# Branching on the core's number ahead of the first steps on TensorE, ScalarE and VectorE

## The chip, the cores and the metric

The kernel runs as one program on the 8 cores of one Trainium2 chip. Each core works by itself; they exchange nothing while they run. The metric is the time of the slowest of the 8 cores in device microseconds. The even cores (0, 2, 4, 6) have one role in the program, the odd cores (1, 3, 5, 7) another.

## What is computed

One layer: an attention-like block with a gated linear scan and then a feed-forward block with 8-bit weights, each with a residual and a layer norm. The reference, cut to what matters:

```python
B, T, D, S, I = 4, 2048, 2048, 2048, 8192
def attn(x):
    xn = rmsnorm(x) * rms_w
    out_gate = silu(xn @ Wga.T) * (xn @ Wgb.T)
    f = sigmoid(xn @ Wf.T + Wf_b)
    z = (xn @ Wz.T) * sigmoid(xn @ Wzg.T)
    h = linear_scan(f, z)            # h_t = f_t * h_{t-1} + z_t, along T
    return (out_gate * h) @ Wout.T + Wout_b + x
def ffn(x):                          # weights are uint8: (w - 128) * scale
    return (silu(x @ Wg.T) * (x @ Wu.T)) @ Wd.T
x = layernorm(x + attn(x))
x = layernorm(x + ffn(x))
```

## The kernel before

**Split over the cores.** Two cores share one of the four sequences. The even core (role a, `roles[0]`) owns its first 1120 positions, the odd core (role b, `roles[1]`) the other 928. Because the scan runs along the positions, the odd core also computes `f`, `zg`, `z` and the scan for the first 1120 positions, to get the state `carry` from which its own scan starts. So both roles begin with the same work on the same 1120 positions, and this common beginning is written once: `tensor_first`, `scalar_first`, `vector_first`, `gpsimd_first` and `sync_first`. After it the two roles differ, and each engine goes on with `tensor_program(t, R)`, `scalar_program(a, R)` and so on, with R one of the two roles.

**The branch.** Every engine has its own instruction stream. On each of the five engines the stream of before holds the first steps, then a branch, then the even role's whole program, then the odd role's whole program:

```python
        def _(v):
            vector_first(v)
            with v.If((v.partition_id() & 1) == 0):
                vector_program(v, roles[0])
            with v.Else():
                vector_program(v, roles[1])
```

The branch is made of two loads of the core's number into a register (TENSOR_LOAD), a register operation and a compare-and-branch. On an even core the stream goes straight on; on an odd core it jumps over the even role's whole program.

**Units.** The work of TensorE is a list of units, each one 256-column slice of a weight matrix. The first six (f, zg, z for two blocks of positions, u = 0 to 5) are plain products, made in `tensor_first` (L599). From unit 6 on, a unit is made by Strassen's scheme: seven products M5, M2, M3, M4, M1, M6, M7 in this order, each of 16 matmuls of 280 columns (`product`, L737), with sums of weight tiles from VectorE (`wsum`, L1105) and sums of input tiles (`xo_first`).

**Around the seam between the first steps and the role's program.** VectorE scales the input (`first_scale`, L1160 and L1162), empties the last plain unit (`first_out(5)`, L1147 and L1155), makes the input's Strassen sums (`first_sums`, L1169, L1171 and L1173, eight rounds), and then, past the branch, the scan of `z` (L1282), two instructions. In TensorE, M5 and M2 of unit 6 need only the scaled input and the emptied banks. M3 and M4 need the input's sums round by round; by M1 all rounds are done. M6 reuses the PSUM slot of M5, so it waits until the result there has been read out. On an even core unit 6 is a `ga` unit and ScalarE reads it out at once (L1003). On an odd core unit 6 is an `f` unit: ScalarE writes the new gate over `fgate` (L999), which the scan reads, so it first waits for the scan:

```python
                if kind == "f":
                    if j == 0 and R.scans[u] > 0:
                        a.wait_ge(s_scan, R.scans[u])
```

**The start.** SP and GpSimd issue the first transfers (`ones`, `rw`, `sel`, the first weights `raw`, and 16 pieces of the input, `xs`) ahead of their own branch. VectorE begins with the scaling of the first weights (L1130), ScalarE with a table load and a one-column operation (L885) and then squares of the input (L862), TensorE with the first plain unit (L599); all of these wait for transfers.

Of the kernel before, what the change touches and what calls it, by code (L numbers as in the profile page):

```python
# [177 lines left out]
def build_program():  # L178
# [243 lines left out]
    with nc.Block() as block:  # L422
# [218 lines left out]
        def tensor_program(t, R):  # L641
# [125 lines left out]
            def tail_norm():  # L767
                t.wait_ge(s_e, R.two[R.N])
                for half_ in range(2):
                    t.wait_ge(s_rows, half_ + 1)  # L770
                    for i in range(2):
                        ins = t.matmul(ps[:, 5, 16 * half_ + i:16 * half_ + i + 7:2],
                                       st3[:, half_, 128 * i:128 * i + 128], sel[:, :, 0], start=True, stop=True)
                    if len(R.tiles) > 8:
                        ins = t.matmul(ps[:, 5, 16 * half_ + 8:16 * half_ + 9], st3[0:32, half_, 256:384],
                                       sel[0:32, 0, 0:1], start=True, stop=True)
                    ins.then_inc(s_sel, 1)
                for j, (at_, _) in enumerate(R.tiles):
                    if j == 1:
                        t.wait_ge(s_fin, fin_counts(R)[3] - TAIL_STEPS + 1)  # L780
                    if j >= 2:
                        t.wait_ge(s_na, j - 1)
                        t.wait_ge(s_nrm, j - 1)
                    for i in range(KD):
                        ins = t.matmul(ps[:, 4 * (j % 2) + i // 4, 128 * (i % 4):128 * (i % 4) + 128],
                                       R.yfin[:, i, at_:at_ + 128], idn[:], start=True, stop=True)
                    ins.then_inc(s_tp, 1)
# [66 lines left out]
        def scalar_first(a):  # L854
            R = roles[0]

            def first_squares(b, k):
                a.wait_ge(s_xi[8 * b + k], 16)
                for j in range(2):
                    if b or k >= 2:  # L860
                        a.wait_ge(s_stat, 16 * b + 2 * (k - 2) + j + 1)
                    a.activation(sq_first[2 * (k % 2) + j][:], xs[:, b, k, j].rearrange("p h n -> p (h n)"),  # L862
                                 AF.Square).then_inc(s_sq, 1)

            def first_root(b):
                a.wait_ge(s_fin, RMS_STEPS * b + 1)
                a.activation(st_first[b][1][:], st_first[b][0][:], AF.Sqrt).then_inc(s_sqrt, 1)
                for h in range(2):
                    a.wait_ge(s_sel, 4 * b + 2 * h + 2)
                    a.activation(rb_first[:, b, h, :], ps[:, 6, 0:NMAX], AF.Copy).then_inc(s_bc, 1)  # L870

            def first_gate(u):
                for q in range(4):
                    row, h = ((0, 0), (1, 0), (0, 1), (1, 1))[q]
                    lo = h * HMAX + R.block[u] * NMAX
                    a.wait_ge(s_pm, 4 * u + q + 1)
                    src = tm[(4 * u + q) % 8][:]
                    if R.kinds[u][0] == "f":
                        a.activation(fb_[:, row, lo:lo + NMAX], src, AF.Sigmoid,
                                     bias=fbv[:, 8 * row:8 * row + 1]).then_inc(s_pa, 1)  # L880
                    else:
                        a.activation(sg[:, row, lo:lo + NMAX], src, AF.Sigmoid).then_inc(s_pa, 1)

            a.wait_ge(s_ones, 16)
            a.activation(warm[:, 1:2], ones[:, 0:1], AF.Sqrt)  # L885
            for k in range(8):
                first_squares(0, k)
            first_root(0)
            a.activation(warm[:, 2:3], ones[:, 0:1], AF.Sigmoid)
            a.wait_ge(s_const, N_CONST)  # L890
            first_gate(0)
            for k in range(2):
                first_squares(1, k)
            first_gate(1)
            a.activation(warm[:, 4:5], ones[:, 0:1], AF.Sqrt)
            for k in range(2, 8):
                first_squares(1, k)
            first_root(1)
            a.activation(warm[:, 3:4], ones[:, 0:1], AF.Sigmoid)
            first_gate(3)  # L900
            first_gate(4)
# [671 lines left out]
        @block.sync  # L1573
        def _(sy):
            sync_first(sy)
            with sy.If((sy.partition_id() & 1) == 0):
                sync_program(sy, roles[0])
            with sy.Else():
                sync_program(sy, roles[1])
# [8 lines left out]

        @block.tensor
        def _(t):  # L1590
            tensor_first(t)
            with t.If((t.partition_id() & 1) == 0):
                tensor_program(t, roles[0])
            with t.Else():
                tensor_program(t, roles[1])

        @block.scalar
        def _(a):
            scalar_first(a)
            with a.If((a.partition_id() & 1) == 0):  # L1600
                scalar_program(a, roles[0])
            with a.Else():
                scalar_program(a, roles[1])

        @block.vector
        def _(v):
            vector_first(v)
            with v.If((v.partition_id() & 1) == 0):
                vector_program(v, roles[0])
            with v.Else():  # L1610
                vector_program(v, roles[1])

    es.close()
# [93 lines left out]
```

## Time and profile before

| | |
|---|---|
| time, median of 3 runs | 2098.49 us (2095.85 to 2098.9) |
| the profiled execution's own time | 2112.55 us |
| its span (first to last instruction of its slowest core, core 6) | 2110.8 us |
| spans of the 8 cores | 2087.9 to 2110.8 us |
| busy share of the slowest core | TensorE 96%, VectorE 62%, ScalarE 39%, GpSimd 6% |

The time is that of the slowest core, and the difference between the profiled execution's own time and its span, 1.75 us, lies outside of the instructions. TensorE is the engine that is busy nearly all the time, so what its idle stretches are and what ends them matters most. The profile does not count register and branch instructions as busy; where an engine waits for nothing but its own instruction stream, the idle time is put down to "issue". Each row of the trace gives, in square brackets, the idle time of that engine ahead of the row and what ended it. The profile's own page is of core 6, an even core; the odd cores have to be read one by one.

### The profile page before, as it was taken

The numbers are of one execution on the slowest core, as the hardware profiler recorded it, in microseconds if no ns is written. First come the engines' busy times: TensorE is split into PE (matmuls) and PEld (weight loads), VectorE is DVE, ScalarE is ACT, GpSimd is POOL, SyncE is SP. The second block draws the span as 40 slices with busy tenths as digits, with TensorE's granted clock in tenths as the row PEclk, the third lists the DMA queues.
The fourth block names the chain that finished last, engine by engine and source line by source line (L and its number), as shares of the span: only waits on it lengthen the run. The fifth ranks groups of instructions, "written<-read, shape, count | busy, mean of one in ns | idle before, by whom it ended". The sixth has DMA issues, their size and how long they took to land.

```text
span 2110.8 us, 42486 instructions; the slowest of 8 cores (2087.9 to 2110.8 us)
## 1 busy us (share of the span) xinstructions
PE 2026.7 (96%) x16844; PEld 1633.7 (77%) x16844; DVE 1309.8 (62%) x2054; ACT 828.0 (39%) x757; POOL 133.4 (6%) x176
## 2 busy tenths in 40 slices
PE   5899999999999979999999999999999999999994
PEld 3577888888877757888888888888888888888883
DVE  3765666666666586666446666556666555666773
ACT  4221222222223345444444444334444334444442
POOL 1000000000000000000000000220000220000220
PEclk9778999999999979999999999999999999999996
DMA  9333444444446314011341111552111552110435
GB/s 153 62 57 64 81 81 79 83 78 78 79 90 106 76 46 158 31 43 39 128 169 43 41 41 41 197 205 69 41 41 41 189 189 93 41 41 24 168 110 176
DMA packets 38089, 188.56 MB, mean 89 GB/s; under 512 B 5312, under 2 KB 5312, under 8 KB 25600
## 3 DMA queue, kind: packets, MB, share of 16 engines
q0 software_dynamic: 18368, 119.15, 23.7%
q1 hardware_dynamic: 19520, 66.60, 9.6%
q8 instruction: 142, 2.33, 0.5%
q14 instruction: 59, 0.48, 0.1%
HBM read 203.96 MB, written 41.29 MB: 116 GB/s over the span
## 4 chain that ended last, share of the span: by engine, by line
PE 91%; DVE 4%; DMA 2%; issue 1%; ACT 1%; POOL 0%; DVEq 0%; ACTq 0%; POOLq 0%
PE ps L737 86%; PE ps L685 2%; PE ps L599 2%; DMA xs<-x_first 1%; DMA raw<-wo 1%; DVE to_a L1570 0%; DVE wsum L1105 0%; DVE yln_a L1304 0%; DVE tt L1300 0%; DVE tt L1301 0%; DVE xo_first L1169 0%; DVE xo_first L1173 0%; PE ps L759 0%; PE ps L644 0%; PE ps L572 0%
## 5 line engine op out<-in xcount | busy, mean ns | idle before, releaser
L737 PE MATMUL ps<-fo_a,wsum 128*128 128x280 bf16 x4800 | 582.5, 283 | 1.8 <-DVE ho_a L1273 1.8
L737 PEld LDWEIGHTS ps<-fo_a,wsum 128*128 128x128 bf16 x4800 | 469.6, 98 | 104.4 <-issue 2.1
L933 ACT ACTIVATE raw<-wu,off 128x4096 bf16<-128x4096 uint8 x100 | 370.3, 3704 | 171.5 <-PE ps L737 157.8
L1105 DVE TENSOR_TENSOR wsum<-raw 128x1024 bf16<-128x1024 bf16 x685 | 423.0, 682 | 19.8 <-ACT raw L933 11.4
L737 PE MATMUL ps<-xo_first,wsum 128*128 128x280 bf16 x2960 | 374.8, 290 | 5.2 <-DVE og L1391 4.2
L737 PEld LDWEIGHTS ps<-xo_first,wsum 128*128 128x128 bf16 x2960 | 296.6, 100 | 77.5 <-issue 5.8
L737 PE MATMUL ps<-ho_a,wsum 128*128 128x280 bf16 x2560 | 311.0, 283 | 0.0
L737 PEld LDWEIGHTS ps<-ho_a,wsum 128*128 128x128 bf16 x2560 | 249.9, 98 | 55.4 <-issue 1.1
L1052 ACT ACTIVATE t<-ps 128x560 f32<-128x560 f32 x137 | 87.3, 637 | 462.9 <-PE ps L737 462.8
L1426 DVE TENSOR_TENSOR t<-ps,t 128x560 f32<-128x560 f32 x137 | 101.6, 742 | 245.1 <-PE ps L737 244.3
L737 PE MATMUL ps<-fo_a,raw 128*128 128x280 bf16 x1920 | 238.6, 283 | 0.0
L737 PEld LDWEIGHTS ps<-fo_a,raw 128*128 128x128 bf16 x1920 | 187.9, 98 | 40.9
L737 PE MATMUL ps<-xo_first,raw 128*128 128x280 bf16 x1184 | 156.1, 292 | 8.1 <-DVE xo_first L1173 7.1
L1458 DVE TENSOR_TENSOR ev<-ps,t 128x560 f32<-128x560 f32 x105 | 77.9, 742 | 130.6 <-PE ps L737 130.5
L1054 ACT ACTIVATE t<-ps 128x560 f32<-128x560 f32 x137 | 87.3, 637 | 166.4 <-PE ps L737 166.4
L737 PEld LDWEIGHTS ps<-xo_first,raw 128*128 128x128 bf16 x1184 | 118.2, 100 | 40.0 <-issue 11.5
L1373 DVE TENSOR_TENSOR t<-t,t 128x560 f32<-128x560 f32 x137 | 101.1, 738 | 64.5 <-ACT t L1054 64.3
L737 PE MATMUL ps<-ho_a,raw 128*128 128x280 bf16 x1024 | 127.3, 283 | 0.0
L737 PEld LDWEIGHTS ps<-ho_a,raw 128*128 128x128 bf16 x1024 | 100.2, 98 | 21.8
L1477 DVE TENSOR_TENSOR ev<-ps,t 128x560 f32<-128x560 f32 x105 | 77.8, 741 | 57.0 <-PE ps L737 53.0
L566 POOL TENSOR_TENSOR ev<-t,yb 128x560 f32<-128x560 f32 x24 | 32.7, 1362 | 752.7 <-DVE t L1426 752.7
L737 PE MATMUL ps<-go_a,wsum 128*128 128x280 bf16 x640 | 77.8, 283 | 0.0
(184 smaller groups left out, 1462.7 us busy)
## 6 DMA issues: line engine op xcount, KB each, us to landing
y_acc<-yb POOLq DMA_DIRECT2D x24, 1120.0 KB, 4.4
yb<-y_acc POOLq DMA_DIRECT2D x24, 1120.0 KB, 6.0
wu<-wg SPq DMA_DIRECT2D x34, 512.0 KB, 3.6
wu<-wu SPq DMA_DIRECT2D x34, 512.0 KB, 3.4
wu<-wdn SPq DMA_DIRECT2D x32, 512.0 KB, 3.3
raw<-wf POOLq DMA_DIRECT2D x8, 1024.0 KB, 8.1
raw<-wzg POOLq DMA_DIRECT2D x8, 1024.0 KB, 8.8
raw<-wz POOLq DMA_DIRECT2D x8, 1024.0 KB, 8.9
```

Source lines behind the costliest of these rows:

```text
L566: g.tensor_tensor(ev[:, 0, 0:R.H], t5[:, R.so[u] % 2, 0:R.H], yb[slot][:, 3, 0:R.H], ALU.add).then_inc(s_dp, 1)
L599: return t.matmul(ps[:, R.bank(u, q), 0:NMAX], raw[R.raw_slot(u)][:, 2 * r + c, k, :], xs[:, R.block[u], k, c, h, :], start=(k == 0 and c ...
L685: return t.matmul(ps[:, R.bank(u, q), 0:w], raw[slot][:, 2 * r + c, k, :], quarter_operand(R, u, c, h, k), start=(k == 0 and c == 0), stop ...
L737: ins = t.matmul(ps[:, 2 * slot + b, 0:w], lhs, op[:, k, b * w:(b + 1) * w], start=(pos in (M5, M2, M1) and k == 0), stop=(k == 7), skip_g ...
L933: a.activation(raw[i % 2][:].rearrange("p a b c -> p (a b c)"), wu8[i % 2][:].rearrange("p a b c -> p (a b c)"), AF.Identity, bias=off[:, ...
L1052: a.activation(cut(u, t5[:, R.so[u] % 2, 0:H]), psv(u, x), AF.Copy).then_inc(s_t, 1)
L1054: a.activation(cut(u, t2[:, R.so[u] % 2, 0:H]), psv(u, y), AF.Copy).then_inc(s_t, 1)
L1105: v.tensor_tensor(W[:, i], A[:, one], A[:, two], op).then_inc(s_ws, 1)
L1373: v.tensor_tensor(tu, tu, t2[:, R.so[u] % 2, 0:H], ALU.add).then_inc(s_d, 1)
L1426: v.tensor_tensor(cut(u, tu), psv(u, z), cut(u, tu), ALU.subtract).then_inc(s_d, 1)
L1458: v.tensor_tensor(cut(u, ev0), psv(u, x), cut(u, tu), ALU.add).then_inc(s_e, 1)
L1477: v.tensor_tensor(cut(u, ev1), psv(u, y), cut(u, tu), ALU.add).then_inc(s_e, 1)
```

## The change

On TensorE, ScalarE and VectorE the branch moves ahead of the first steps, and the first steps are written into both of its sides. SP and GpSimd are not changed: they still issue the first transfers and branch after them.

```diff
         @block.tensor
         def _(t):
-            tensor_first(t)
             with t.If((t.partition_id() & 1) == 0):
+                tensor_first(t)
                 tensor_program(t, roles[0])
             with t.Else():
+                tensor_first(t)
                 tensor_program(t, roles[1])
...
         @block.vector
         def _(v):
-            vector_first(v)
             with v.If((v.partition_id() & 1) == 0):
+                vector_first(v)
                 vector_program(v, roles[0])
             with v.Else():
+                vector_first(v)
                 vector_program(v, roles[1])
```

The edit of ScalarE is the same. What moves in VectorE's stream at its beginning, where L1130 is the scaling of the first weights:

```order
-L1605 UNCONDITIONAL_BRANCH
+L1607 UNCONDITIONAL_BRANCH
+L1609 TENSOR_LOAD partition_id_ptr
+L1609 TENSOR_LOAD partition_id
+L1609 REGISTER_ALU
+L1609 COMPARE_AND_BRANCH
 L1130 TENSOR_SCALAR raw_43<-raw_43,rw 128x2x128 x16
 L1109 TENSOR_SCALAR stf_0_83<-ps 128x140
```

The two loads of the core's number and the compare-and-branch now stand ahead of everything that VectorE does. At the seam, between the last input sums (L1171, L1173) and the scan (L1282), the same four instructions are gone:

```order
 L1171 TENSOR_TENSOR xo_first<-xo_first 128x560
 L1173 TENSOR_TENSOR xo_first<-xo_first 128x2x560
-L1608 TENSOR_LOAD partition_id_ptr
-L1608 TENSOR_LOAD partition_id
-L1608 REGISTER_ALU
-L1608 COMPARE_AND_BRANCH
 L1282 SCALAR_TENSOR_TENSOR hscan<-fgate,zval 128x1120 x2
 L1105 TENSOR_TENSOR wsum_49<-raw_44 128x1024 x5
```

Now the scan follows the last input sum directly, on both sides of the branch. In TensorE's stream the seam lies between the last plain unit (L599, `raw_45`) and M5 and M2 of unit 6 (L737, `wsum_48`):

```order
 L599 MATMUL ps<-xs,raw_44 128x280 x64
 L599 MATMUL ps<-xs,raw_45 128x280 x64
-L1592 TENSOR_LOAD partition_id_ptr
-L1592 TENSOR_LOAD partition_id
-L1592 REGISTER_ALU
-L1592 COMPARE_AND_BRANCH
 L737 MATMUL ps<-xo_first,wsum_48 128x280 x32
 L737 MATMUL ps<-xo_first,raw_43 128x280 x32
```

M5 of unit 6 now follows the last plain matmul directly. The streams of SP and GpSimd are the same as before.

## Rows read from the trace of the kernel before

**Rows 1.** Spans and mean granted TensorE clock, two cores of each role.

```profile
core 3: 2097.2 us, clock 0.973
core 4: 2093.0 us, clock 0.979
core 5: 2093.7 us, clock 0.976
core 6: 2110.8 us, clock 0.966
```

**Rows 2.** Core 5 (odd) around the seam: start, us, engine, line, work, count [idle before].

```profile
77.78 5.29 PE L599 MATMUL ps<-xs,raw 128*128 128x280 bf16 x43
...
86.05 1.51 DVE L1147 TENSOR_TENSOR tm<-ps,rb_first 128x280 f32<-128x280 f32 x4
...
92.33 6.38 PE L737 MATMUL ps<-xo_first,wsum 128*128 128x280 bf16 x32 [9.26 <-DVE xo_first L1173]
...
101.58 0.73 DVE L1173 TENSOR_TENSOR xo_first<-xo_first 128x1120 bf16<-128x1120 bf16 x1
...
102.45 2.31 PE L737 MATMUL ps<-xo_first,raw 128*128 128x280 bf16 x18 [1.27 <-DVE xo_first L1173]
...
104.59 2.07 PE L737 MATMUL ps<-xo_first,wsum 128*128 128x280 bf16 x16
105.81 4.87 DVE L1282 TENSOR_TENSOR_SCAN hscan<-fgate,zval 128x1120 bf16<-128x1120 bf16 x2 [3.51 <-issue]
110.78 1.35 ACT L999 ACTIVATE fgate<-ps,fbv 128x560 bf16<-128x560 f32 x2 [11.34 <-DVE hscan L1282]
...
111.65 5.28 PE L737 MATMUL ps<-xo_first,wsum 128*128 128x280 bf16 x32 [4.99 <-ACT fgate L999]
```

**Rows 3.** Core 5 by stretches: PE, PEld, DVE, ACT, POOL busy, PEclk, DMA share, GB/s.

```profile
81.80:102.30 20.50, 9.47 (x57) 6.20 (x55) 20.50 (x39) 2.56 (x3) 0.56 (x1) 0.75 0.52 87
102.40:104.70 2.30, 2.25 (x19) 1.83 (x20) 0.00 (x0) 0.00 (x0) 0.00 (x0) 1.00 0.03 11
111.60:117.00 5.40, 5.35 (x36) 3.71 (x36) 4.56 (x8) 1.39 (x2) 0.00 (x0) 0.75 0.00 0
```

**Rows 4.** Core 4 (even) around the seam.

```profile
88.39 6.15 PE L737 MATMUL ps<-xo_first,wsum 128*128 128x280 bf16 x32 [4.77 <-DVE tm L1147]
...
103.01 4.01 PE L737 MATMUL ps<-xo_first,raw 128*128 128x280 bf16 x18 [1.04 <-DVE xo_first L1173]
...
103.92 4.88 DVE L1282 TENSOR_TENSOR_SCAN hscan<-fgate,zval 128x1120 bf16<-128x1120 bf16 x2 [1.06 <-issue]
...
106.86 5.88 PE L737 MATMUL ps<-xo_first,wsum 128*128 128x280 bf16 x48
...
113.55 3.97 PE L737 MATMUL ps<-xo_first,wsum 128*128 128x280 bf16 x32 [0.80 <-DVE t L1426]
```

**Rows 5.** Core 4 by stretches, behind its wait for the sums.

```profile
102.90:107.00 4.10, 3.99 (x20) 2.70 (x21) 3.08 (x2) 0.64 (x1) 0.00 (x0) 0.56 0.00 0
107.00:112.80 5.80, 5.74 (x49) 4.48 (x46) 5.70 (x8) 0.64 (x1) 0.00 (x0) 1.00 0.00 0
```

**Rows 6.** Core 3 (odd): the same two TensorE rows as of core 5.

```profile
98.22 6.87 PE L737 MATMUL ps<-xo_first,wsum 128*128 128x280 bf16 x32 [11.54 <-DVE xo_first L1173]
...
115.47 6.78 PE L737 MATMUL ps<-xo_first,wsum 128*128 128x280 bf16 x32 [4.66 <-ACT fgate L999]
```

**Rows 7.** Core 5: each engine's first operations.

```profile
2.72 1.28 ACT L885 ACT_TABLE_LOAD   x1 [2.72 <-DMA ones<-ones_bf]
...
12.97 3.22 DVE L1130 TENSOR_SCALAR raw<-raw,rw 128x256 bf16<-128x256 bf16 x16 [12.97 <-DMA sel<-sel_f]
14.71 1.23 ACT L862 ACTIVATE sq_first<-xs 128x560 bf16<-128x560 bf16 x2 [10.49 <-DMA xs<-x_first]
...
14.76 2.03 PE L599 MATMUL ps<-xs,raw 128*128 128x280 bf16 x8 [14.76 <-DVE raw L1130]
```

**Rows 8.** Core 5, 12 to 26 us: the queue that carries instructions.

```profile
q14 instruction: 4, 0.03, 1.0%
```

More of the change, by code:

```diff
@@ L1598, in _ @@
         def _(a):
-            scalar_first(a)
             with a.If((a.partition_id() & 1) == 0):
+                scalar_first(a)
                 scalar_program(a, roles[0])
             with a.Else():
+                scalar_first(a)
                 scalar_program(a, roles[1])
```

## The prediction

> **What bounds the kernel now.** I read the cores first. The spans of the two roles lie close together: the even core 4 took 2093.0 us and the odd core 5 2093.7, both at a clock of 0.976 or more; core 3, odd, took 2097.2 and core 6, even, 2110.8, at lower clocks [rows 1]. The metric is the slowest of eight, so a gain on one role alone is worth only the distance to the slowest core of the other. This is the first thing to see, and it halves every sum below.
>
> Then I read the timeline around the seam, on an odd and on an even core. On core 5 TensorE ends its last plain matmul at 83.07 us (77.78 + 5.29) and starts M5 of unit 6 at 92.33, after 9.26 us of idleness; on core 3 this gap is 11.54 [rows 2, 6]. On the even core 4 it is 4.77 [rows 4]. VectorE stands still at its own branch, put down to issue: 3.51 us on core 5, 1.06 on core 4 [rows 2, 4]. The difference between the roles is the jump over the other role's program.
>
> Last, which of these idle times is on the path. VectorE is busy for all 20.50 us from 81.8 to 102.3 us [rows 3], and M3 of unit 6 needs its last input sum: that ends at 102.31, and TensorE goes on at 102.45 [rows 2]. So TensorE's 9.26 us gap costs nothing on its own; M3 would wait for VectorE anyway. Behind it, on the odd core, M3's last round, M4 and M1 run until 106.66 (104.59 + 2.07), and then TensorE waits 4.99 us for ScalarE's readout of the f gate (L999), which waits for the scan, which waited behind VectorE's branch [rows 2]. That is the path: sum, branch 3.51, scan 4.87, readout, M6. On the even core nothing waits for the scan; TensorE runs from 103.01 on, and waits once, 0.80 us, for VectorE's L1426 [rows 4].
>
> **The change part by part.** *VectorE's branch on odd cores.* Without it the scan starts at 102.3 instead of 105.81. Scan 4.87, 0.1 to the start of L999 (as 105.81 + 4.87 to 110.78 shows), one of L999's two operations at 1.35 / 2 = 0.67: M6 could start at 102.31 + 4.87 + 0.1 + 0.67 = 108.0, 3.6 us earlier than 111.65.
>
> *TensorE's branch on odd cores.* M5 can start at 83.1. M5's last steps and M2 wait for VectorE's scales and for the banks that L1147 empties (from 86.05 [rows 2]), so both are done by about 89, not 98.7. Then TensorE has two matmuls in each of VectorE's rounds, until 102.4. Before, it was still working on M5 and M2 in that time, and was granted the full clock, 1.00 (2.4 GHz), for what followed: 18 matmuls in 2.31 us [rows 2, 3]. On the even core M5 and M2 were early already (done at 94.5), the rounds left TensorE mostly idle, and the same 18 matmuls took 4.01 us at a mean clock of 0.56, that is nearly all at 1.2 GHz; after them 48 took 5.88 at 1.00 [rows 4, 5]. I expect the odd core to behave as the even one does: 18 matmuls until 102.45 + 4.01 = 106.5, then M1 at 2.05, end 108.5. That is later than 108.0, so TensorE sets the start of M6: 108.5, a gain of 3.15 us. The moved branch of TensorE thus takes 0.5 us of the other's gain.
>
> *The idle wait before M6 shrinks to nothing.* Before, M6 and M7 came after 4.99 idle us and took 5.28 us at a clock of 0.75 (core 3: 6.78) [rows 2, 3, 6]. Without the wait they should run at the rate of the even core's 48, 5.88 / 48 = 0.123 us each: 3.9 us, or 4.1 at the rate of rows 2 (2.07 / 16). Gain 5.28 - 4.1 = 1.2 on core 5, 6.78 - 4.1 = 2.7 on core 3.
>
> *Even cores.* VectorE loses 1.06 us of idleness and with it TensorE its wait of 0.80 before unit 7 [rows 4]. TensorE's gap of 4.77 is hidden by VectorE's sums as on the odd cores, and its clock in the rounds was already low. Gain 0.8 on core 4, nothing on an even core that shows no such wait.
>
> *ScalarE's branch.* Its last operation of the first steps is long past when it next has work (it waits for TensorE's M5 result, behind TensorE's gap), so it is costed at nothing. If that cover were gone it would cost what VectorE's did, 1 to 3.5 us.
>
> *The branches at the start.* All three engines now load the core's number and, on odd cores, jump, before their first step. In the trace VectorE first works at 12.97 us, TensorE at 14.76, ScalarE at 2.72 with 1.5 us of preparation that is needed only at 14.71; each waits for a transfer [rows 7]. The price of a branch lies between VectorE's 3.51 in a quiet stretch and core 3's whole TensorE gap of 11.54, part of which is waiting for VectorE [rows 2, 6]. If it begins at 1 us (an allowance of mine), the worst ends at 12.5, and at 14.0 with ScalarE's preparation: below 12.97 and 14.71. Value: 0. What is not free are the bytes: between 12 and 26 us, when SP and GpSimd jump, the instruction queue brought 0.03 MB in 1.0% of 14 us, that is 0.14 us of all DMA engines [rows 8]. Three engines, one with a longer stream, may bring 0.05 to 0.1 MB, by that row 0.2 to 0.5 us of delay of the input, on odd cores alone; I take 0.3.
>
> *A rule beside it.* The trace shows 3.51 us at the odd core's branch against 1.06 at the even core's, and instruction packets on core 5 [rows 2, 4, 8]. The Trainium skill, page "Runtime: NRT & Kernel Launch", section "Instruction fetch mechanics", says that a taken branch to a place outside the window already fetched stalls the engine until a DMA has brought the code; by that rule, the trace agrees, only odd cores jump. The same rule speaks against this change: the fetch moves into the stretch in which every engine waits for its first transfers. What it would make here is the second rival.
>
> *Sum.* Core 5: 3.15 + 1.2 - 0.3 = 4.0, so 2089.7. Core 3: 3.15 + 2.7 - 0.3 = 5.5, so 2091.7. Core 4: 0.8, so 2092.2. Core 6: 0 to 0.8, and with it the profiled execution's own time: 2112.55 would stay 2111.8 to 2112.55. That execution was slowed by its clock on core 6; the runs' median, 2098.49, less 1.75 for what lies outside of the span, means a slowest core of 2096.7, like core 3 here. If it is an even core, the gain is 0 to 0.8; if an odd one, it is up to 5.5, but ends at the next even core (core 4: 4.5 below 2096.7). I take 1.5 us, nearer to the first, since one lightly throttled even core among four suffices to keep the time up: **2097.0 us**.
>
> **The rivals.** *A: the odd cores set the median.* For it: core 5 is above core 4, and core 3, the slowest of its die, is odd [rows 1]. Against: the slowest of all was even. Time: 2098.49 less 4.5 to 5.5, 2093.5.
>
> *B: the jump costs at the start what it cost at the seam.* Three engines fetch at once, among the first transfers. It decides from a stall of 12 us on; at 16 us VectorE starts 3 to 4 us late, and TensorE about as much, of which its own waits for the input absorb a part. The odd cores then lose their gain of 4, the even ones don't jump: no change, 2098.
>
> *C, on the other side: the clock stays low.* After the change TensorE is mostly idle from 89 to 102.4 us on all cores, on core 4 some 5 us longer than before. If the lower level lasts for the next 48 matmuls (M1, M6, M7) as well, each takes 4.01 / 18 = 0.223 instead of 0.123 us: 48 x 0.100 = 4.8 us, on the even cores with nothing against it. Time 2098.49 + 4.8 = 2103.3. It is slower by over 0.2% from 42 such matmuls on. Against it: on core 4 the rounds from 94.5 on gave just this low clock, and it was back after the 18 [rows 4, 5].
>
> *D: nothing is gained even on odd cores*, because VectorE's next work, not the seam, holds unit 7. It ran from the scan without a break, so it moves up with it; I give this little.
>
> **How the numbers follow.** My forecast (both roles as computed, an even core sets or soon sets the time): 0.58; A 0.20; B 0.09; C 0.07; D 0.06. A measurement of this kernel tells about 0.2% from no change, 4.2 us. Faster by more: A and a few hundredths of the forecast, 0.23. Slower by more: C and a little of B should the even cores be hit too, 0.10. Within: 0.67. Range: down to A with core 3's full 5.5 and a spread of the runs of 1.5 us, 2092; up to the median of before plus part of C and that spread, 2101. The forecast's own range is 2094.5 to 2099.
>
> **What would show it.** Odd cores: VectorE's scan starts within 0.2 us of the last sum; TensorE's gap before M5 falls below 1 us; the 18 matmuls take about 4 us instead of 2.31; the 4.99 us wait for L999 falls below 0.5; spans of odd cores fall by 4 to 5.5 against even ones. Even cores: the idle 1.06 before the scan is gone, the span changes by under 1 us. Start: first operations at 13 and 14.8 us as before. Wrong: first operations after 14 on odd cores (B), more than 20 matmuls at the low clock after 102.4 us (C), or even cores that change by more than 1 us at the seam.

## The result and the profile after

The changed kernel took 2095.46 us (median of 20 executions), the kernel before 2097.99 in the same rounds. In some executions the four cores of a die (cores 0 to 3, 4 to 7) run at a much lower clock and take tens to hundreds of us more; except for these two medians, every time and ratio below leaves such executions out, and every mean over cores leaves out such a die. That leaves 11 executions of the changed kernel, median 2094.0 and mean 2093.8 us, and 16 of the kernel before, median 2097.3 and mean 2097.5. The ratio is 0.9983, with a 95% interval of 0.9975 to 0.9991, so the change took 3.6 us (1.9 to 5.2) off a time of 2098.

The forecast was 1.5 us less, the measurement says 3.6. That is inside the range, which was drawn wide enough to take in a rival. Five of the eight cores of the profiled execution, the shortest and the longest among them:

```profile
core 3: 2087.3 us, clock 0.980
core 4: 2089.7 us, clock 0.978
core 5: 2089.1 us, clock 0.978
core 6: 2089.3 us, clock 0.978
core 7: 2090.8 us, clock 0.978
```

No role stands out any more, and all eight lie within 3.5 us; its own time was 2092.62 us, 1.82 more than the slowest span. [Rows 1] had the odd core 5 above the even core 4. Next, core 5 around the seam (start, us, engine, line, work, count, idle before), against [rows 2]:

```profile
83.86 1.59 PE L737 MATMUL ps<-xo_first,wsum 128*128 128x280 bf16 x12
...
88.05 2.07 PE L737 MATMUL ps<-xo_first,wsum 128*128 128x280 bf16 x16 [0.42 <-DVE tm L1147]
...
102.53 0.73 DVE L1173 TENSOR_TENSOR xo_first<-xo_first 128x1120 bf16<-128x1120 bf16 x1
103.19 4.86 DVE L1282 TENSOR_TENSOR_SCAN hscan<-fgate,zval 128x1120 bf16<-128x1120 bf16 x2
103.41 4.23 PE L737 MATMUL ps<-xo_first,raw 128*128 128x280 bf16 x18 [1.04 <-DVE xo_first L1173]
107.47 5.88 PE L737 MATMUL ps<-xo_first,wsum 128*128 128x280 bf16 x48
108.14 1.34 ACT L999 ACTIVATE fgate<-ps,fbv 128x560 bf16<-128x560 f32 x2 [16.88 <-DVE hscan L1282]
...
115.04 3.97 PE L737 MATMUL ps<-xo_first,wsum 128*128 128x280 bf16 x32
```

The bracket behind the scan (3.51, issue) is gone: the scan follows the last sum at once. TensorE's gap of 9.26 us before M5 is gone too. The 18 matmuls take 4.23 us instead of 2.31, and M1, M6 and M7 are one row of 48 without an idle time: the wait of 4.99 us has disappeared. From the end of the last sum to the first matmul of unit 7 it is 115.04 - 103.26 = 11.8 us. In the kernel before it was 118.61 - 102.31 = 16.3 us; there unit 7 of core 5 began with this row:

```profile
118.61 3.97 PE L737 MATMUL ps<-xo_first,wsum 128*128 128x280 bf16 x32
```

Core 4, even, against [rows 4], and core 5 by stretches (columns as in [rows 3]) against [rows 3, 5]:

```profile
82.25 1.59 PE L737 MATMUL ps<-xo_first,wsum 128*128 128x280 bf16 x12
...
101.58 4.86 DVE L1282 TENSOR_TENSOR_SCAN hscan<-fgate,zval 128x1120 bf16<-128x1120 bf16 x2
101.80 3.95 PE L737 MATMUL ps<-xo_first,raw 128*128 128x280 bf16 x18 [1.04 <-DVE xo_first L1173]
105.59 9.70 PE L737 MATMUL ps<-xo_first,wsum 128*128 128x280 bf16 x80
```

```profile
103.50:107.40 3.90, 3.90 (x18) 2.42 (x18) 3.90 (x2) 0.00 (x0) 0.00 (x0) 0.50 0.00 0
107.50:113.00 5.50, 5.50 (x49) 4.52 (x47) 4.92 (x10) 2.21 (x3) 0.00 (x0) 1.00 0.01 1
```

On the even core the idle 1.06 before the scan and the 0.80 before unit 7 are gone: 80 matmuls in one row. So is TensorE's 4.77 before M5: M5's first 12 matmuls now follow the last plain matmul, although the bracket of [rows 4] put that gap down to VectorE. On core 5 the low level (0.50, 1.2 GHz) covers the 18 matmuls, and the full one is back for the next 48.

What got worse is the start. Core 5, against [rows 7] and, for the queues that carry instructions (0 to 26 us), [rows 8]:

```profile
11.10 1.28 ACT L885 ACT_TABLE_LOAD   x1 [11.10 <-issue]
14.78 3.22 DVE L1130 TENSOR_SCALAR raw<-raw,rw 128x256 bf16<-128x256 bf16 x16 [14.78 <-DMA sel<-sel_f]
17.51 2.03 PE L599 MATMUL ps<-xs,raw 128*128 128x280 bf16 x8 [17.51 <-DVE raw L1130]
```

```profile
q14 instruction: 8, 0.07, 1.3%
q8 instruction: 2, 0.03, 0.5%
```

ScalarE's first operation, at 2.72 us before, comes at 11.10, and it waited for its own instructions (issue). VectorE starts at 14.78 instead of 12.97, TensorE at 17.51 instead of 14.76, both still put down to transfers and what follows them. The last input sum ends at 103.26 instead of 102.31. Part of this is the spread between cores: VectorE of the four odd cores started at 14.3 to 15.1, before at 13.0 to 14.5.

### The profile page after: what moved, and what is told of

It reads as the page before. It is cut to its first block, busy times and chain, and to the rows that moved or that the text cites. A ratio compares the mean times of both kernels' runs of the same rounds, so it can differ in the third digit from the quotient of the medians.

```text
span 2090.8 us, 33654 instructions; the slowest of 8 cores (2087.3 to 2090.8 us)
## 1 busy us (share of the span) xinstructions
PE 1983.7 (95%) x11712; PEld 1116.8 (53%) x11712; DVE 1433.5 (69%) x2410; ACT 865.4 (41%) x888; POOL 158.7 (8%) x216
## 3 DMA queue, kind: packets, MB, share of 16 engines
q1 hardware_dynamic: 22176, 64.24, 10.2%
## 4 chain that ended last, share of the span: by engine, by line
PE 89%; DVE 6%; DMA 2%; issue 2%; ACT 1%; POOL 0%; DVEq 0%; POOLq 0%; ACTq 0%
PE ps L737 84%; PE ps L685 2%; PE ps L599 2%; DMA xs<-x_first 1%; DVE wsum L1105 1%; DVE hscan L1282 1%; DMA raw<-wo 1%; PE ps L644 0%; ACT sqo L1023 0%; PE ps L572 0%; DVE to_b L1570 0%; DVE xo_first L1173 0%; DVE xo_first L1169 0%; DVE yln_b L1304 0%; DVE tt L1301 0%
## 5 line engine op out<-in xcount | busy, mean ns | idle before, releaser
L1105 DVE TENSOR_TENSOR wsum<-raw 128x1024 bf16<-128x1024 bf16 x805 | 497.4, 684 | 19.4 <-ACT raw L933 10.2
L737 PE MATMUL ps<-fo_b,wsum 128*128 128x464 bf16 x2400 | 482.1, 360 | 2.9 <-DVE ho_b L1273 2.9
L737 PEld LDWEIGHTS ps<-fo_b,wsum 128*128 128x128 bf16 x2400 | 235.2, 98 | 239.3 <-issue 5.2
L737 PE MATMUL ps<-xo_b,wsum 128*128 128x464 bf16 x1600 | 322.2, 360 | 6.1 <-DVE og L1391 5.4
L1052 ACT ACTIVATE t<-ps 128x464 f32<-128x464 f32 (+1 forms) x161 | 91.4, 568 | 420.1 <-PE ps L737 407.5
L737 PE MATMUL ps<-ho_b,wsum 128*128 128x464 bf16 x1280 | 256.8, 359 | 0.2 <-DVE yb L1420 0.2
L737 PEld LDWEIGHTS ps<-xo_b,wsum 128*128 128x128 bf16 x1600 | 156.9, 98 | 164.6 <-issue 9.5
L1426 DVE TENSOR_TENSOR t<-ps,t 128x464 f32<-128x464 f32 (+1 forms) x161 | 105.3, 654 | 192.0 <-PE ps L737 189.5
L737 PE MATMUL ps<-xo_first,wsum 128*128 128x280 bf16 x1680 | 211.3, 286 | 12.5 <-DVE t L1426 10.7
L737 PE MATMUL ps<-fo_b,raw 128*128 128x464 bf16 x960 | 197.8, 359 | 0.0
L737 PEld LDWEIGHTS ps<-xo_first,wsum 128*128 128x128 bf16 x1680 | 165.2, 99 | 53.6 <-issue 14.8
L737 PEld LDWEIGHTS ps<-ho_b,wsum 128*128 128x128 bf16 x1280 | 124.6, 98 | 126.0 <-issue 2.8
L1458 DVE TENSOR_TENSOR ev<-ps,t 128x464 f32<-128x464 f32 (+1 forms) x129 | 84.9, 658 | 124.2 <-PE ps L737 121.0
L1054 ACT ACTIVATE t<-ps 128x464 f32<-128x464 f32 (+1 forms) x161 | 91.4, 567 | 159.1 <-PE ps L737 159.1
L737 PEld LDWEIGHTS ps<-fo_b,raw 128*128 128x128 bf16 x960 | 93.9, 98 | 94.1
L737 PE MATMUL ps<-xo_b,raw 128*128 128x464 bf16 x640 | 131.9, 359 | 0.0
L1477 DVE TENSOR_TENSOR ev<-ps,t 128x464 f32<-128x464 f32 (+1 forms) x129 | 84.7, 657 | 44.5 <-PE ps L737 44.1
L737 PE MATMUL ps<-ho_b,raw 128*128 128x464 bf16 x512 | 105.5, 359 | 0.0
L737 PE MATMUL ps<-xo_first,raw 128*128 128x280 bf16 x672 | 87.7, 288 | 9.4 <-DVE xo_first L1173 9.4
L737 PEld LDWEIGHTS ps<-xo_b,raw 128*128 128x128 bf16 x640 | 62.6, 98 | 62.7
```

The costliest lines, as they stand in the source:

```text
L737: ins = t.matmul(ps[:, 2 * slot + b, 0:w], lhs, op[:, k, b * w:(b + 1) * w], start=(pos in (M5, M2, M1) and k == 0), stop=(k == 7), skip_g ...
L1052: a.activation(cut(u, t5[:, R.so[u] % 2, 0:H]), psv(u, x), AF.Copy).then_inc(s_t, 1)
L1054: a.activation(cut(u, t2[:, R.so[u] % 2, 0:H]), psv(u, y), AF.Copy).then_inc(s_t, 1)
L1105: v.tensor_tensor(W[:, i], A[:, one], A[:, two], op).then_inc(s_ws, 1)
L1426: v.tensor_tensor(cut(u, tu), psv(u, z), cut(u, tu), ALU.subtract).then_inc(s_d, 1)
L1458: v.tensor_tensor(cut(u, ev0), psv(u, x), cut(u, tu), ALU.add).then_inc(s_e, 1)
```

## Experiments

All were measured in rounds with the kernel before, in three sets on three chips. The times given are medians. "Odd span" and "even span" are means over all cores of that role; for the kernel before they are 2092.7 and 2090.0 us in the first set (itself again, VectorE, TensorE, VectorE and ScalarE), 2093.1 and 2090.2 in the second (ScalarE, filler, all five, sides exchanged before) and 2093.0 and 2091.1 in the third (the rest). Where a seam is given as an interval, it runs from the end of the last input sum to the first matmul of unit 7.

**The kernel before, against itself.**

> The kernel before once more, for the spans of its cores run by run, which the runs shown so far don't give. Theory 1 (the odd cores set the time before): in most runs the slowest core is odd, the slowest odd core stands 3 us or more above the slowest even one, near 2096 to 2097, and the slowest even core is at 2091 to 2093. Theory 2 (an even core sets the time, as forecast): in most runs the slowest core is even, and the slowest odd and even core are within 1.5 us of each other.

Ratio 1.0003 (0.9993 to 1.0013). An odd core was the slowest in 7 of its 8 executions, and in 29 of 29 of the executions that it was compared with, whose slowest odd core took 2094.6 us on average and slowest even core 2092.1. So the role that sets the time before is the odd one, almost always, by 2.5 us. Over all three sets it was 68 of 76, by 2.1 us on average (by 1.2 in the third set).

**VectorE's branch alone.**

> Only VectorE's branch is moved ahead of its first steps; TensorE and ScalarE branch at the seam as before. Theory 1 (on odd cores the path runs through VectorE's branch, the scan and the readout): the whole gain on odd cores is kept, and somewhat more, since TensorE comes late to M5 and M2 and so has the full clock for the 18 matmuls: from the end of the last input sum to the start of unit 7 about 11.2 us, against 16.3 before and 11.8 with all three moved; time 2093 to 2094. Theory 2 (TensorE's own gap of 9 us at the seam is what costs): odd cores keep at least half of their 5 us loss, and the time is 2095.5 to 2097.5.

```diff
         @block.vector
         def _(v):
-            vector_first(v)
             with v.If((v.partition_id() & 1) == 0):
+                vector_first(v)
                 vector_program(v, roles[0])
             with v.Else():
+                vector_first(v)
                 vector_program(v, roles[1])
```

2092.5 us, ratio 0.9984 (0.9975 to 0.9993); odd span 2088.7, even 2088.7. Core 5, the same view of the seam:

```profile
94.56 6.45 PE L737 MATMUL ps<-xo_first,wsum 128*128 128x280 bf16 x32 [11.69 <-DVE xo_first L1169]
100.85 3.98 PE L737 MATMUL ps<-xo_first,raw 128*128 128x280 bf16 x32
...
102.03 4.86 DVE L1282 TENSOR_TENSOR_SCAN hscan<-fgate,zval 128x1120 bf16<-128x1120 bf16 x2
104.67 2.07 PE L737 MATMUL ps<-xo_first,wsum 128*128 128x280 bf16 x16
...
107.86 3.97 PE L737 MATMUL ps<-xo_first,wsum 128*128 128x280 bf16 x32 [1.12 <-ACT fgate L999]
...
113.55 3.97 PE L737 MATMUL ps<-xo_first,wsum 128*128 128x280 bf16 x32
```

TensorE still stands 11.69 us before M5, and it costs nothing: M4 ends at 104.8, M1 fits before the readout. The scan follows the last sum without a gap, and unit 7 begins 11.5 us after the scan's start, 0.4 earlier than with all three branches moved (115.04 - 103.19 = 11.9). The seam is 11.4 us. The whole gain can be had from VectorE's branch.

**TensorE's branch alone** (the same edit in `_(t)`).

> Only TensorE's branch is moved ahead of its first steps. Theory 1: M5 starts right behind the last plain matmul, but TensorE still waits for the scan and the readout before M6; the 18 matmuls take about 4.2 us instead of 2.3, inside of that wait; the time stays within 1.5 us of before (2096 to 2098), with up to 1 us gained because the wait before M6 is shorter and the clock behind it higher. Theory 2: most of the gain shows here, 2093.5 to 2095.

2094.3 us, ratio 0.9988 (0.9979 to 0.9998); odd span 2090.5, even 2089.6. Core 5:

```profile
101.77 4.05 PE L737 MATMUL ps<-xo_first,raw 128*128 128x280 bf16 x18 [1.04 <-DVE xo_first L1173]
105.36 4.87 DVE L1282 TENSOR_TENSOR_SCAN hscan<-fgate,zval 128x1120 bf16<-128x1120 bf16 x2 [3.74 <-issue]
...
111.20 5.64 PE L737 MATMUL ps<-xo_first,wsum 128*128 128x280 bf16 x32 [3.48 <-ACT fgate L999]
...
118.53 3.97 PE L737 MATMUL ps<-xo_first,wsum 128*128 128x280 bf16 x32
```

VectorE's 3.74 us stay, the wait for L999 stays at 3.48, and unit 7 begins 16.9 us after the sum that ends at 101.62, against 16.3 before. The low clock behind the rounds (4.05 us for 18) is there. One core does not tell the whole, though. On the odd cores 1 and 3 M6 and M7 took 3.97 us, at the full clock, and the seam was 15.1 and 15.3 us; on 5 and 7 they took 5.64, and it was 16.9 and 16.7. The mean is 16.0, against 17.1 in the two profiles of the kernel before (16.3 to 17.7, cores 3 and 7 of the first left out for their lower clock). So the shorter wait before M6 gave about 1 us, on half of the cores. But the last sum ended 1.0 us later here, so that unit 7 began no earlier (118.4 against 118.5 on average). The odd spans are nevertheless 2.2 us shorter than before, and the time lies where the second theory had it, not the first. Where that comes from, behind the start of unit 7, is not found; it does not add to what VectorE's part gives, since the three together gain no more than VectorE's alone.

**VectorE's and ScalarE's branches** (both edits, TensorE's not).

> VectorE's and ScalarE's branches are moved ahead, TensorE's stays at the seam. Theory 1: as with VectorE's alone, time 2093 to 2094 and within 0.05% of it, since ScalarE's branch lies in a stretch in which it waits for TensorE anyway. Theory 3 (ScalarE's branch costs as soon as VectorE's is gone): this one is faster than VectorE's alone by 1 us or more.

2093.7 us, ratio 0.9988 (0.9978 to 0.9998); odd span 2089.0, even 2090.0. The odd span is within 0.3 us of that of VectorE's part alone.

**ScalarE's branch alone.**

> Only ScalarE's branch is moved ahead of its first steps. Theory 1: nothing to gain at the seam, since ScalarE there waits for TensorE; a fetch more among the first transfers costs 0.2 to 0.5 us on odd cores; time as before, 2096 to 2097.5. Theory 3 (ScalarE's branch is on the path too): 1 us or more faster than before.

2096.5 us, ratio 1.0000 (0.9988 to 1.0012), odd span 2093.0. Its branch alone already puts its first operation as late as the three together did; core 5:

```profile
10.60 1.28 ACT L885 ACT_TABLE_LOAD   x1 [10.60 <-issue]
14.18 3.22 DVE L1130 TENSOR_SCALAR raw<-raw,rw 128x256 bf16<-128x256 bf16 x16 [14.18 <-DMA sel<-sel_f]
```

So a jump at the start of the program costs ScalarE about 10.60 - 2.72 = 7.9 us, where VectorE's at the seam cost 3.51 with the loads, and it is hidden behind the wait for the input. ScalarE is ready at 12.1 (10.60 + 1.28 + 0.20), its next work comes at 14.7 or later.

**The sides of the branch exchanged, in the kernel before** (in all five streams; the odd cores fall through and the even ones jump).

> The kernel before with the two sides of every branch exchanged: the odd role's program stands first, so that odd cores go straight on at the seam and even cores jump. Theory 1 (the jump makes the difference, not the role): VectorE's idle time ahead of the scan becomes about 1.0 us on odd cores and 3.5 on even ones; odd cores gain 2.5 us at M6 and up to 1.5 more by the clock behind it; even cores lose 2.5 us ahead of unit 7; the slowest core is now even, time 2095 to 2097. Rival (the odd role's own program or data make its branch long): the two idle times stay 3.5 on odd and 1.0 on even cores and nothing changes.

```diff
-            with v.If((v.partition_id() & 1) == 0):
-                vector_program(v, roles[0])
-            with v.Else():
-                vector_program(v, roles[1])
+            with v.If((v.partition_id() & 1) == 1):
+                vector_program(v, roles[1])
+            with v.Else():
+                vector_program(v, roles[0])
```

Odd span 2090.7, even 2091.6 (ten cores each). Against before in the same set (2093.1 and 2090.2) odd fell by 2.4 and even rose by 1.4. The scan and unit 7 on the even core 4, and the scan on the odd core 5:

```profile
105.63 4.88 DVE L1282 TENSOR_TENSOR_SCAN hscan<-fgate,zval 128x1120 bf16<-128x1120 bf16 x2 [3.67 <-issue]
...
115.25 6.03 PE L737 MATMUL ps<-xo_first,wsum 128*128 128x280 bf16 x32 [5.11 <-DVE t L1426]
```

```profile
102.18 4.87 DVE L1282 TENSOR_TENSOR_SCAN hscan<-fgate,zval 128x1120 bf16<-128x1120 bf16 x2 [0.79 <-issue]
```

The long idle time goes with the jump, not with the role. For VectorE, loads and compare cost 0.8 to 1.1 us, the jump 2.5 to 2.9 more. TensorE's branch at the seam cost more on either side. Its gap before M5 was 8.3 to 13.8 us on the odd cores of the two profiles of before, which jump, and 0.9 to 6.6 on the even ones, which fall through; with the sides exchanged it was 8.2 to 13.1 on the even cores and 2.5 to 7.5 on the odd ones. Where TensorE's branch alone had moved, no core had such a gap, so it was its own branch and not VectorE, to which the brackets put it down. VectorE's sums hide it.

VectorE's stall costs the even cores time too, though [rows 4] showed only 0.80 us: unit 7 of core 4 now waits 5.11 us for VectorE's L1426. The seam is 13.2 to 13.5 us on the even cores (10.5 to 10.7 before on those at the full clock level, so 2.7 more) and 12.3 us on the odd cores 1, 5 and 7 (17.1 before, 4.8 less). The odd cores gain more than the stall itself, since their M6 waits for L999 and with it for the scan, and M6 and M7 then run behind an idle time. The spans show less than that; where the rest went, the exchange in the changed kernel shows below.

**Filler matmuls in the rounds.** The changed kernel, with seven more matmuls of 280 columns ahead of each round of M3 of unit 6, whose results nobody reads, to keep TensorE busy between 89 and 102 us.

> The changed kernel with 7 more matmuls of 280 columns ahead of each of the eight rounds of M3 of unit 6, into a PSUM bank that nothing reads (56 matmuls of added work, whose results are not used). They fill TensorE's waits for VectorE's sums. Theory 1 (the low clock behind the rounds costs 1.9 us, of which odd cores win back only what the scan leaves): the 18 matmuls take 2.3 us instead of 4.2 on all cores; odd cores gain about 0.4 us more (M6 then waits for the readout), even ones about 1.8 us less what VectorE's L1426 holds back; time 0.5 to 1.5 us below the changed kernel. Rival (the clock of that stretch doesn't matter, or the added matmuls hold up the rounds): no gain, or up to 1 us slower.

```diff
+                R_first_op = first[:, M5, 0, 0:NMAX]
...
                 for k in range(8):
+                    if u == N_FIRST_UNITS and pos == M3:
+                        if k == 0:
+                            t.wait_ge(s_bc, 4)
+                        for _ in range(7):
+                            t.matmul(ps[:, 6, 0:NMAX], wsum[0][:, SUM_OF[M5], 0, :], R_first_op,
+                                     start=True, stop=True)
                     if u == N_FIRST_UNITS:
```

2093.0 us, ratio 0.9984 (0.9973 to 0.9994), the same as the change; the 0.5 to 1.5 us of the expectation are not there. Core 5:

```profile
103.11 2.31 PE L744 MATMUL ps<-xo_first,raw 128*128 128x280 bf16 x18 [0.43 <-DVE xo_first L1180]
105.25 2.07 PE L744 MATMUL ps<-xo_first,wsum 128*128 128x280 bf16 x16
108.71 3.97 PE L744 MATMUL ps<-xo_first,wsum 128*128 128x280 bf16 x32 [1.39 <-ACT fgate L1006]
...
114.36 3.97 PE L744 MATMUL ps<-xo_first,wsum 128*128 128x280 bf16 x32
```

With TensorE busy, the 18 matmuls take 2.31 us again, and unit 7 begins 11.4 us after the sum that ends at 102.96 (11.8 in the changed kernel). The clock's whole price on an odd core is thus 0.4 to 0.5 us; of the 1.9 us that TensorE wins on the 18, it then waits 1.39 for the `fgate` readout (L1006 here, L999 in the other kernels, as the filler shifts the lines by seven). On the even cores too TensorE then waits, 1.36 us for the work of L1426 (L1433 here), and their seam is 9.5 us against 9.7 to 10.3 in the changed kernel. Odd spans were 2088.0 and even ones 2089.3; the changed kernel had 2088.9 and 2089.9 in its first set and 2088.2 and 2089.2 in a later one, so the spans show no more than the spread between sets.

**All five branches early** (SP and GpSimd also branch ahead of their first transfers), and **SP's and GpSimd's alone.** The edit of GpSimd is the same as that of SP.

> The changed kernel with the branches of SP and GpSimd moved ahead of their first transfers as well. Theory 1 (a branch at the start costs what nothing covers): the first transfer is issued later by two loads and a compare, 1 to 2 us on even cores, and by the jump, 3.5 to 6 us in all, on odd ones; the whole start shifts by that, so that odd cores are 3 to 6 us and even ones 1 to 2 us slower than with the changed kernel; time 2096 to 2100. Rival (the start has slack even there): no difference from the changed kernel within 1 us.

> Of the kernel before, SyncE's and GpSimd's branches alone go ahead of their first transfers; the three computing engines branch where they did before. Theory (the first transfers of the eight cores share one road, so that the cores that fall through load faster while the others still fetch their side): on the odd cores the first transfers go out 2 us or more later than 1.06 and the first matmul starts 2 us or more later; on the even cores sel lands at least 1 us earlier after its issue than the 11 us of before, the sums of the input end sooner, and their spans fall by 2 us or more against 2090; the odd ones rise to 2094 or more and set the time, 2098 to 2100. Rival (the even cores' gain with all five branches early came from their own engines' branches): even spans stay at 2089.5 to 2090.5.

```diff
         def _(sy):
-            sync_first(sy)
             with sy.If((sy.partition_id() & 1) == 0):
+                sync_first(sy)
                 sync_program(sy, roles[0])
             with sy.Else():
+                sync_first(sy)
                 sync_program(sy, roles[1])
```

All five: odd span 2095.1, even 2084.6 (twelve cores each). Two executions took 2097.4 and 2098.3 us. The odd cores are 6.2 us above the changed kernel, where the theory had 3 to 6; the even ones, for which the theory said 1 to 2 us more and its rival no difference, are 5.3 us shorter. The run with the queues alone was made to find out why. It took 2102.0 us, ratio 1.0025 (1.0013 to 1.0037), slower; odd span 2098.5, even 2087.1. The even spans fell, as its theory has it. With the queues alone, the start on the even core 4 and on the odd core 5:

```profile
2.64 0.41 SPq L425 DMA_DIRECT2D ones<-ones_bf  x1
...
12.41 3.23 DVE L1130 TENSOR_SCALAR raw<-raw,rw 128x256 bf16<-128x256 bf16 x16 [12.41 <-DMA sel<-sel_f]
13.69 2.02 PE L599 MATMUL ps<-xs,raw 128*128 128x280 bf16 x8 [13.69 <-DVE raw L1130]
```

```profile
5.17 3.94 SPq L425 DMA_DIRECT2D ones<-ones_bf  x1
8.88 0.69 POOL L466 DMA_DIRECT2D raw<-wf  x1 [8.17 <-issue]
23.61 2.63 DVE L1130 TENSOR_SCALAR raw<-raw,rw 128x256 bf16<-128x256 bf16 x13 [23.61 <-DMA sel<-sel_f]
24.35 2.03 PE L599 MATMUL ps<-xs,raw 128*128 128x280 bf16 x8 [24.35 <-DVE raw L1130]
```

The odd core's weights go out at 8.88 instead of 1.58 us, and its first matmul comes 9.6 us later than before. The even core issues its transfers 1.6 us later than before and yet starts 1.7 us earlier (15.39 before): its `sel` took 8.7 us from issue to landing, against 11.6 before, while the odd cores' transfers had not yet gone out. Of the 4.0 us that the even spans fell (2091.1 to 2087.1), 1.3 stand at the last input sum (102.3 to 101.0 us on average), and 1.7 at the output, which took the even cores 30.4 us instead of 32.1. So a jump at the start costs little as long as only computing engines jump; where the queues' own engines do, it delays the first matmul of an odd core by 9.6 us and lengthens the odd spans by 5.5 (2093.0 to 2098.5).

**The changed kernel and VectorE's part, once more on one chip.**

> The changed kernel itself, on the chip on which VectorE's part alone runs again, to compare the two without a second chip between them. Theory (three jumps at the start cost the odd cores 1 to 2 us): median near 2094, odd cores at 2089, even ones at 2090. Rival (the earlier difference between the two was between chips): no more than 0.5 us between this and VectorE's part alone.

> VectorE's branch alone goes ahead of its first steps; TensorE and ScalarE branch where they did before. Theory: what the change gives the odd cores is the 3.5 us that VectorE stood before its scan, and TensorE's and ScalarE's part gives nothing more and costs at the start, so 1 to 2 us below the changed kernel in the median (2092 to 2093), TensorE's first matmul on the odd cores 0.5 to 1 us earlier than there. Rival: TensorE's part is worth something that this lacks (its late M5), then 1 us or more above the changed kernel.

2092.9 and 2092.8 us; ratios 0.9964 (0.9937 to 0.9991) and 0.9982 (0.9972 to 0.9992); odd spans 2088.2 and 2088.8, even 2089.2 and 2089.6. The 1 to 2 us by which I had expected VectorE's part to win are not there, so the earlier difference (2094.0 and 2092.5) was one between sets and chips. TensorE's first matmul on the odd cores did come 0.7 us earlier with VectorE's part alone (15.5 against 16.2 on average), as expected. Neither version beats the other.

**The sides exchanged in the changed kernel** (the edit shown above, in all five streams).

> The changed kernel with its two sides exchanged in all five branches: the odd cores fall through and the even ones jump. Theory (the jump at the start is paid by whoever jumps, 1 to 2 us): ScalarE's first operation at 10 to 12 us on the even cores and at 2.8 on the odd ones; the even cores' spans, 2089.9 in the changed kernel, rise to about 2091, the odd ones fall to 2088, so the even cores set nearly every run and the median is 2095. Rival (what the odd cores lose at the start has nothing to do with the jump, but with their work or their place): spans as in the changed kernel, 2094.

2095.9 us, ratio 0.9988 (0.9971 to 1.0005). Even span 2086.8, odd 2092.0, an odd core the slowest in 9 of 9: the opposite of both my theory and its rival. The start went as the theory has it (ScalarE's first operation at 10.2 to 10.8 us on even cores, 2.8 to 3.0 on odd ones), and so did the seam; unit 7 began on the odd cores at 113.5 to 116.3 us, as in the changed kernel (113.1 to 115.8). The difference is at the other end. Output of the cores 4 and 5 in the changed kernel by stretches (last column GB/s), the even core first:

```profile
2056.00:2061.00 5.00, 4.25 (x57) 3.82 (x55) 4.32 (x4) 3.89 (x4) 0.00 (x0) 0.84 1.02 406
2064.00:2078.00 14.00, 0.42 (x8) 0.24 (x5) 1.87 (x2) 1.67 (x2) 0.00 (x0) 0.64 1.04 274
```

```profile
2064.00:2078.00 14.00, 5.76 (x74) 5.16 (x71) 7.09 (x6) 6.32 (x6) 0.00 (x0) 0.74 1.04 273
2080.00:2087.00 7.00, 0.00 (x0) 0.00 (x0) 0.00 (x0) 0.00 (x0) 0.00 (x0) 0.50 1.02 342
```

and with the sides exchanged, even and odd:

```profile
2068.00:2082.00 14.00, 0.00 (x0) 0.00 (x0) 0.67 (x1) 0.52 (x1) 0.00 (x0) 0.59 1.04 317
```

```profile
2068.00:2082.00 14.00, 4.89 (x77) 4.14 (x74) 7.49 (x6) 6.81 (x6) 0.00 (x0) 0.88 1.04 333
```

While core 4 writes and core 5 does not yet, it writes at 406 GB/s; while both write in full, each gets 273 to 333; in 2080 to 2087 us core 5 got 342 beside 175 of core 4, which was finishing. From the first output to the end of the span an odd core took 25.4 us in the changed kernel, 29.1 with the sides exchanged, and 22.4 where it began its output 18 us behind the even one (queues alone); an even core 33.3, 30.0 and 30.4. In the second profile of the changed kernel it was 25.0 and 32.1. The 4 us more of the odd cores and 2 to 3 less of the even ones are about what their spans changed (3.8 more, 2.4 less). The last us of the two roles are thus not independent.

The lead of the even core doesn't explain the change: it began its output 5.7 us before the odd one with the sides exchanged and 6.5 to 7.3 in the two profiles of the changed kernel. With the sides exchanged in the kernel before, where the two began together (cores 4 to 7), the odd cores' output took 29.1 and 30.4 us and the even ones' 29.1 and 30.8, against 24.1 and 32.1 on average in the second profile of the kernel before. So the longer output of the odd cores goes with the exchange of the sides, in both kernels. It is also why the odd spans of the exchanged kernel before fell by no more than 2.4 us: the odd cores 5 and 7 began their output at 2062.0 us on average, against 2069.1 in the second profile of before, 7 us earlier, and took 5.7 us longer over it. Which of the two gets how much, why the exchange changes it, and why the pair wrote at 547 GB/s in one and 650 in the other, stays open. The Trainium skill, page "HBM Reference", section "Specifications (TRN2)", says that the two cores of a domain share its bandwidth and that each gets about 358 GB/s when both stream. That they share, the trace agrees; the rate was lower here, 273 to 333 GB/s, and the measurement decides.

## Why the prediction was right or wrong, point by point

**The slowest core: the step that failed.** The prediction took 1.5 us because "one lightly throttled even core among four suffices to keep the time up". In 68 of 76 executions of before an odd core was the slowest, and on average the slowest odd core stood 2.1 us above the slowest even one (2.5 in the first set). So rival A's mechanism held, at a chance of 0.20: the gain of the odd cores counts until the next even core, and what the even ones gain comes on top. Its size was too large (4.5 to 5.5; measured 3.6), since it took the distance from a slowest core at 2096.7 to core 4's forecast 2092.2. That the time fell within the stated range is thus no merit of the forecast's own account of the slowest core; it is the seam's sum, which was right, that carries it. The level that rival A gave, 2093.5 us, came within 0.5 of the measured median of 2094.0 by luck: it was reckoned from 2098.49, and the 16 executions of before have 2097.3. After the change the slowest even core is at 2091.9 and the slowest odd at 2091.0, an odd core the slowest in 4 of 11. The row that misled me was core 6 at 2110.8 and a clock of 0.966 [rows 1]; cores 4 and 5, 0.7 apart, were one draw of a difference that is 2.7 on average in the first set.

**VectorE's branch on odd cores.** Right. The scan starts as the last sum ends, and M6 can start at 108.14 + 0.67 = 108.8, 5.6 us after the sum (forecast 5.7). VectorE's part alone gave the ratio of the whole.

**TensorE's branch, and the clock.** Right in direction and size at the seam. The 18 matmuls took 4.23 us (forecast 4.01). M6 started at 107.47 + 16 x 0.1225 = 109.4, 6.2 us after the last sum; before it was 111.65 - 102.31 = 9.3, so the gain is 3.2 (forecast 3.15). TensorE's early M5 has no use of its own at the seam where VectorE's branch has moved too, and the filler confirms the 0.5 us that its low clock takes back. What TensorE's part alone gains behind the seam, 2.2 us of odd span, no term of the prediction has. And the reading that part of core 3's gap of 11.54 was waiting for VectorE was wrong: with TensorE's branch moved, M5 starts at once.

**M6 and M7.** 32 x 0.1225 = 3.9 us instead of 5.28, a gain of 1.4 (forecast 1.2). Together with the line above, core 5's seam became 4.5 us shorter, 16.3 to 11.8 (forecast 4.35).

**Even cores.** The 1.06 and the 0.80 are gone. Spans fell by 0.1 us from one set to another (2090.0 to 2089.9) and by 1.9 within the third (2091.1 to 2089.2), which is more than the forecast of 0 to 0.8.

**ScalarE's branch.** Nothing, right: 1.0000 alone.

**The branches at the start.** Mis-sized: 0 for the stall and 0.3 for its bytes, together 0.3. The bytes were as expected, 0.10 MB on core 5, but the last sum of the odd cores ends at 102.5 us on average over the two profiles of the changed kernel, and at 101.4 over those at a clock of 0.976 or more in the two of before: 1.1 us later. The even cores' last sum, on cores that jump nowhere, ended at 103.0 against 102.3, 0.7 later, so no more than about 0.4 us is left for what only the jumping cores have. The claim that the first operations stay at 13 and 14.8 was wrong: on the odd cores of the profile shown VectorE began at 14.3 to 15.1 and TensorE at 16.4 to 17.5. Rival B's mechanism was there, but at a quarter of its price at most (1.1 of 4 us). Its threshold of 12 us was not put to the test: ScalarE's jumps ended at 10.0 to 11.9 us, and for VectorE and TensorE the brackets still name transfers and what follows them, not issue.

**The sum for the odd cores.** Forecast 4.0 for core 5; measured over all odd cores 3.8 from one set to another (2092.7 to 2088.9) and 4.8 within the third (2093.0 to 2088.2).

**Rival C.** Refuted: the clock was back after 18 matmuls, as [rows 5] had it. **Rival D** too: unit 7 moved up with the scan, from 16.3 to 11.8 us behind the last sum.

## What to carry to other kernels

Before halving a sum because "the time is that of the slowest core", count over many executions which role is the slowest: one profile, in which an even core at a lower clock stood out, showed the wrong one. A branch by the core's number cost VectorE about 1 us on the side that falls through and 3.5 on the side that jumps, and TensorE up to 6.6 and 13.8 at the same place, so it belongs where its engine waits for a transfer or for another engine anyway. Of several engines the one with its work on the path (VectorE here) brought the whole gain alone, and moving those that issue the first transfers made this kernel slower. A long idle bracket (9.26 us of TensorE) was worth nothing, one of 3.51 was worth the whole gain: follow who waits behind it.

## What the hardware showed that I had not expected

- A jump at the very start of the program took ScalarE 7.9 us with no other computing engine jumping (10.60 instead of 2.72), more than twice VectorE's whole branch at the seam (3.51) and about as much as TensorE's there (8.3 to 13.8). On SP and GpSimd it was 4.1 and 7.3 us to their first issue (5.17 and 8.88 instead of 1.06 and 1.58).
- The first transfers of the cores slow each other: with the odd cores' transfers late, `sel` landed on an even core after 8.7 us instead of 11.6, and the even cores' last input sum ended 1.3 us earlier.
- The output of two neighbouring cores shares its rate (406 GB/s alone, 273 to 333 each together), and the exchange of the sides, not the lead of one core, shifted time from one role's output to the other's: with the sides exchanged the even spans fell by 2.4 us and the odd ones rose by 3.8 against the changed kernel on the same chip (2089.2 to 2086.8, 2088.2 to 2092.0), with the odd cores' seam unchanged.
